# Two attentions that sum and weigh in one pass, and the front and feed-forward parts as one block

**Trace summary.** The page is one execution under the profiler, slowest core; times in us unless marked ns, Lnnn a source line. Parts: engine busy times, 40 slices in busy tenths (PEclk is TensorE's granted clock), DMA queues, the critical chain, the costliest instruction groups (busy, mean ns, idle before and its releaser), DMA issues. The chain is left out here.

```text
span 898.4 us, 11629 instructions
## 1 busy us (share of the span) xinstructions
PE 829.1 (92%) x3990; PEld 531.7 (59%) x3990; DVE 584.9 (65%) x1013; ACT 339.6 (38%) x578; POOL 236.8 (26%) x297
## 2 busy tenths in 40 slices
PE   7889999997989999998999898998888999999997
PEld 6634444443367778787888445875655665465444
DVE  3767777667548888884555723687557676766552
ACT  1546666665432222223332233431333333333410
POOL 3445554552012222211221002112212323231221
PEclk8989999998999999999999999999999999999999
DMA  8774444512022222223321670002331011110000
GB/s 209 255 232 162 170 167 167 176 36 94 1 69 79 93 93 94 93 74 120 136 93 47 241 281 1 1 1 51 88 122 36 19 30 48 47 27 22 12 12 24
DMA packets 34167, 83.64 MB, mean 93 GB/s; under 512 B 7170, under 2 KB 13188, under 8 KB 31012
## 3 DMA queue, kind: packets, MB, share of 16 engines
q1 hardware_dynamic: 31216, 79.34, 27.1%
q10 hardware_dynamic: 2900, 3.66, 1.4%
HBM read 65.54 MB, written 2.10 MB: 75 GB/s over the span
## 5 line engine op out<-in xcount | busy, mean ns | idle before, releaser
L485 DVE TENSOR_REDUCE mx<-ps 128x4 f32<-128x512 f32 x128 | 84.3, 686 | 41.2 <-PE ps L332 40.4
L865 POOL TENSOR_TENSOR RW<-RW,RB 128x1024 f32<-128x1024 f32 (+1 forms) x28 | 53.9, 1926 | 177.4 <-DMA RB<-in_base 177.4
L434 ACT ACTIVATE PT<-ps 128x512 f32<-128x512 f32 x128 | 73.6, 597 | 55.7 <-PE ps L353 55.2
L919 ACT ACTIVATE WH<-RB 128x1024 fp32r<-128x1024 f32 (+1 forms) x28 | 23.7, 848 | 146.7 <-DVE RB L929 107.0
L1771 ACT ACTIVATE PT<-ps 128x512 f32<-128x512 f32 x64 | 38.2, 596 | 99.3 <-PE ps L1589 99.2
L353 PE MATMUL ps<-Q,KB 128*128 128x512 f32 x128 | 67.0, 542 | 4.2 <-ACT Q L438 2.3
L332 PE MATMUL ps<-KB,Q 96*128 96x512 f32 x128 | 57.3, 464 | 11.5 <-DVE mx L485 7.0
L957 PE MATMUL ps<-XH,WH 128*128 128x512 f32 x208 | 65.3, 395 | 2.4 <-DVE WLO L932 2.0
L957 PE MATMUL ps<-XLO,WH 128*128 128x512 f32 x208 | 64.2, 390 | 0.0
L957 PE MATMUL ps<-XH,WLO 128*128 128x512 f32 x208 | 64.0, 389 | 0.0
L932 DVE TENSOR_TENSOR WLO<-RB,WH 128x1024 fp32r<-128x1024 f32 (+1 forms) x28 | 32.4, 1159 | 46.9 <-ACT WH L919 46.9
(11 more groups left out here) (321 smaller groups left out, 1802.0 us busy)
## 6 DMA issues: line engine op xcount, KB each, us to landing
SW<-in_w SPq DMA_DIRECT2D x7, 1536.0 KB, 6.7
SB<-in_base SPq DMA_DIRECT2D x7, 1536.0 KB, 9.9
Q<-QH SPq DMA_DIRECT2D x120, 64.0 KB, 2.0
RW<-in_w SPq DMA_DIRECT2D x14, 512.0 KB, 3.8
RB<-in_base SPq DMA_DIRECT2D x14, 512.0 KB, 4.6
Q<-QL SPq DMA_DIRECT2D x60, 64.0 KB, 2.0
RW<-in_w SPq DMA_DIRECT2D x14, 256.0 KB, 3.0
RB<-in_base SPq DMA_DIRECT2D x14, 256.0 KB, 3.3
```

The source lines that it names most:

```text
L434: nc.scalar.activation(s.PT[:, j % DEPTH, :], ps[:, 2 + j % 2, :], ACT.Exp, scale=SCALE).then_inc(exp_done, 1)
L485: nc.vector.tensor_reduce(s.mx[:, q, g, 0:HL], ps[:, j % 2, :].rearrange("p (h k) -> p h k", h=HL), AX.X, ALU.max).then_inc(s_taken, 1)
L865: self.nc.gpsimd.tensor_tensor(part(s.RW, first, p), part(s.RW, first, p), part(s.RB, first, p), ALU.subtract).then_inc(self.diff_done, 1)
```

**Old kernel.**

| what | value |
|---|---|
| time, median of 3 (lowest to highest) | 893.54 us (888.63 to 894.55) |
| profiled execution, own time | 900.17 us |
| its span in the profile | 898.4 us |
| busy in the span: PE, PEld | 829.1 us (92%), 531.7 us (59%) |
| busy in the span: DVE, ACT, POOL | 584.9 us (65%), 339.6 us (38%), 236.8 us (26%) |
| first attention, 90 to 118 us: PE, DVE, ACT busy of 28 us | 26.64, 20.85, 18.71 us |
| last slot and block end, 230 to 258 us: PE busy, granted clock | 23.14 of 28 us, 0.94 |
| second attention, 760 to 820 us: PE, DVE, ACT busy of 60 us | 57.49, 41.06, 21.84 us |

**Task.**

```python
# layer 0, attention over channels: 16 heads of 8 channels, keys and values are one projection
k = v = to_k(context) @ proj_k                  # 128 keys per sequence
p = softmax(q.T @ k / sqrt(8));  msg = p @ v    # per head
x = x + mlp2(relu(bn(mlp1(concat(x, merge(msg))))))
# layer 0, feed-forward: weights binarised around a base
w = base + mean(abs(w - base)) * sign(w - base)             # for w1, w3, w2
x = x + (silu(ln(x) @ w1.T) * (ln(x) @ w3.T)) @ w2.T
...
# layer 2, attention: 32 query heads of 16, 8 key heads
p = softmax(q @ k.T / sqrt(16));  x = x + (p @ v) @ Wo
```

**Modification.** VE's zeros of a head become ones in the columns of a partner head, so that one product gives the messages of one head and the sums of another; the heads go to two banks by halves, where sums and messages lie on swapped rows. ScalarE copies the second bank's low and high rows (by a factor of 1 or 0 for each row), VectorE adds the first bank's; the result is one tile of sums (dens) and one of messages (num). TensorE picks one row of each head's sums, turned (pick); VectorE inverts the few numbers and repeats them; TensorE turns them back (spread); VectorE multiplies. The second attention is changed alike. The front block and the feed-forward part become one block; in the front's last slot the turns come later, the first weights' sign and high part move behind it, and the first gate products go g, u for the first half of tokens before the last turn. Dequantisation of a later layer's weights begins one step later. The core of the diff:

```diff
     def pe_messages(pe, b, p, h):
         if h == 0:
             pe.wait_ge(ve_ready, b + 1)
+            pe.wait_ge(msg_done, 2 * b)
...
+        elif h == 2:
+            pe.wait_ge(halves_done, 2 * b)
         for g in range(4):
-            last = nc.tensor.matmul(ps[32 * g:32 * g + 32, PV, :], VE[:, p, g, h, :], s.PT[...], start=(h == 0), stop=(h == HL - 1))
+            last = nc.tensor.matmul(ps[32 * g:32 * g + 32, PV[h // 2], :], VE[:, p, g, h, :], s.PT[...], start=(h % 2 == 0), stop=(h % 2 == 1))
-    def pe_denominators(pe, b, p, h):
...
-            last = nc.tensor.matmul(ps[32 * g:32 * g + 32, DEN, :], s.ones_blk[HL][:, h, :], s.PT[:, (4 * h + g) % DEPTH, :], ...)
+    def pe_pick(pe, b):
+        pe.wait_ge(swapped_done, b + 1)
+        pe.wait_ge(halves_done, 2 * b + 2)
+        for c in range(4):
+            last = nc.tensor.matmul(ps[:, PV[1], 16 * c:16 * c + 16], s.dens[:, c * P:(c + 1) * P], s.pick[:, 0:16], start=True, stop=True)
+    def pe_spread(pe, b):
+        pe.wait_ge(rden_done, b + 1)
+        pe.wait_ge(num_done, b + 1)
+        for c in range(4):
+            last = nc.tensor.matmul(ps[:, PV[0], c * P:(c + 1) * P], s.rrep[:, c * P:(c + 1) * P], s.ident, start=True, stop=True)
+    def act_halves(act, b):
+        act.wait_ge(pv_done, (b + 1) * HL)
+        nc.scalar.activation(s.dens[:, :], ps[:, PV[1], :], ACT.Identity, scale=s.low_rows).then_inc(halves_done, 1)
+        nc.scalar.activation(s.num[:, :], ps[:, PV[1], :], ACT.Identity, scale=s.high_rows).then_inc(halves_done, 1)
     def dve_normalise(dve, b):
+        nc.vector.scalar_tensor_tensor(s.dens[:, :], ps[:, PV[0], :], s.high_rows, s.dens[:, :], ALU.mult, ALU.add).then_inc(swapped_done, 1)
+        nc.vector.scalar_tensor_tensor(s.num[:, :], ps[:, PV[0], :], s.low_rows, s.num[:, :], ALU.mult, ALU.add).then_inc(num_done, 1)
+    def dve_invert(dve, b):
+        nc.vector.reciprocal(s.rden[:, :], ps[:, PV[1], 0:64]).then_inc(inverted, 1)
+        nc.vector.tensor_copy(s.rrep (128x512), s.rden repeated 8 times).then_inc(rden_done, 1)
+    def dve_message(dve, b):
         for half in range(2):
-            nc.vector.reciprocal(s.rden[:, part], ps[:, DEN, part]).then_inc(rden_done, 1)
-            nc.vector.tensor_tensor(s.msg[:, part], ps[:, PV, part], s.rden[:, part], ALU.mult).then_inc(msg_done, 1)
+            nc.vector.tensor_tensor(s.msg[:, part], ps[:, PV[0], part], s.num[:, part], ALU.mult).then_inc(msg_done, 1)
...
# TensorE's slot of the first attention
-                    if j == 0 and tail:
-                        pe_mlp_x(pe, b - 1, 0)
+                    elif j == 3 and tail:
+                        pe_pick(pe, b - 1)
                     elif j == 5 and tail:
+                        pe_spread(pe, b - 1)
+                    elif j == 7 and tail:
                         pe_mlp_message(pe, b - 1, 0)
...
+                pe_messages(pe, b, p, 3)
+                if next_scores:
+                    pe_mlp_x(pe, b, 0)
# ScalarE's slot
                     act_exp(act, b, j)
+                    if j == 0 and has_before(b, 1):
+                        act_halves(act, b - 1)
# one block: every engine's queue goes on
             mlp(NB - 1)
-            ffn.pe_turn(pe, 6)
+            ffn.program_pe(pe)
# second attention, TensorE
+                if C:
+                    pe_pick(pe, b - 1)
                 if core:
                     pe_turned(pe, b, 1)
                 if D_:
                     pe_turn(pe, "D", b - 2)
+                if C:
+                    pe_spread(pe, b - 1)
                 if core:
                     pe_turned(pe, b, 2)
+                if D_:
+                    pe_attend(pe, b - 2)
                 if C:
                     pe_merge(pe, b - 1)
```

More of the change, by code:

```diff
@@ L230, in channel_attention @@
                   (s.wk0, t["wk0"]), (s.bk0_row[0:1, :], t["bk0_row"])]
[L231 to L232 removed]
+    const_loads = [(s.ident, t["ident"]), (s.neg[96:128], t["neg4"]), (s.pick[:, :], t["pick"])]
+    late_loads = [(s.wm0, t["wm0"]), (s.w1m0, t["w1m0"]), (s.w1x0, t["w1x0"]), (s.w2_0, t["w2_0"]), (s.mask2, t["mask2"])]
     KEYS, CONST, LATE = 16 * len(keys_loads), 16 * len(const_loads), 16 * len(late_loads)
@@ L582, in _ @@
             pool.wait_ge(s.ones_ready, CONSTANTS)
+            for h in range(HL):
+                at = 8 * (h ^ 2)
+                nc.gpsimd.memset(s.VE[:, :, :, h, at:at + 8], 1.0).then_inc(ve_ones, 1)
             pool_rstd(pool, 0, 1)
@@ L601, in _ @@
             fe.pool_rstd(pool, NB - 2, 0)
+            ffn.program_pool(pool)
+            for handle in s.current + [fe.stats, fe.moments, fe.eps_added, fe.rstd]:
+                pool.sem_clear(handle)
         @block.tensor
@@ L735, in slot @@
                     if not has_after(b, 1):
[L736 to L741, removed]
+                        if j in (7, 9, 11, 13, 15):
+                            ffn.act_take(act, (j - 7) // 2)
                     if j == 3 and has_after(b, 2):
                         act_queries(act, b + 2, p)
-                    elif j == 6 and has_before(b, 1):
+                    elif j == 8 and has_before(b, 1):
                         act_relu(act, b - 1, 0)
@@ L752, in _ @@
                 slot(b, b % 2)
+            act_halves(act, NB - 1)
+            ffn.act_sign(act, 0, 0, 0)
             ffn.act_take(act, 5)
+            ffn.act_high(act, 0, 0, 0)
             for h in range(2):
@@ L786, in last_slot @@
                     ffn.dve_normalise(dve, k)
+                    if k == 1:
+                        dve_invert(dve, b - 1)
+                    if k == 1:
+                        dve_message(dve, b - 1)
                     if k:
@@ L808, in slot @@
                     return
+                if has_before(b, 1):
+                    dve_invert(dve, b - 1)
                 for j in range(J):
@@ L829, in _ @@
             dve_normalise(dve, NB - 1)
+            dve_invert(dve, NB - 1)
             ffn.dve_normalise(dve, 6)
+            dve_message(dve, NB - 1)
+            ffn.dve_low(dve, 0, 0, 0)
             ffn.dve_split(dve, 6)
             dve_add(dve, NB - 1)
+            ffn.program_dve(dve)
+    fe.mbase += NB
 class Ffn:
@@ L925, in dve_weights, with dve_multiply @@
     def dve_weights(self, dve, first, j, p):
-        s, part, n, v = self.s, self.part, self.step(first, j), self.nc.vector
+        self.dve_multiply(dve, first, j, p)
+        self.dve_low(dve, first, j, p)
+    def dve_multiply(self, dve, first, j, p):
+        s, n, v = self.s, self.step(first, j), self.nc.vector
         dve.wait_ge(self.sign_done, n + 1)
@@ L930, in dve_weights, with dve_low @@
         last.then_inc(self.wp_done, 1)
+    def dve_low(self, dve, first, j, p):
+        s, part, n, v = self.s, self.part, self.step(first, j), self.nc.vector
         dve.wait_ge(self.whi_done, n + 1)
@@ L936, in pe_gate_up_first @@
         pe.wait_ge(self.wlo_done, 1)
-        for h in range(2):
-            if h:
[L939 to L947, removed]
+        for h, m, ready in ((0, 0, self.g_ready), (0, 1, self.u_ready), (1, 0, self.g_ready), (1, 1, self.u_ready)):
+            if (h, m) == (0, 1):
+                self.pe_turn(pe, NB - 1)
+            elif (h, m) == (1, 0):
+                pe.wait_ge(self.xlo_done, NB)
+            for c in range(DC):
+                for k, (w, x) in enumerate(((s.WH, s.XH), (s.WH, s.XLO), (s.WLO, s.XH))):
+                    last = nc.tensor.matmul(s.ps[:, 2 * m + h, :], w[:, 0, m, c * P:(c + 1) * P], x[:, c, 4 * h:4 * h + 4, :].rearrange("p b t -> p (b t)"),
+                                            start=(c == 0 and k == 0), stop=(c == DC - 1 and k == 2))
+            if h:
+                last.then_inc(ready, 1)
     def pe_gate_up(self, pe, j, p):
@@ L993, in pe_down @@
             last.then_inc(self.o_ready, 1)
[L995 to L1030, removed]
-                        self.pe_gate_up_first(pe)
-                slots(pe, gate_up, I)
-                slots(pe, lambda j, p: self.pe_down(pe, j, p), I)
-            @block.scalar
-            def _(act):
-                dq.load(act)
-                self.act_take(act, NB - 1)
-                def gate(j, p):
-                    if has_after(j, 1, I):
-                        self.act_weights(act, 0, j + 1, 1 - p)
-                    else:
-                        self.act_weights(act, 2, 0, 0)
-                    self.act_silu(act, j, p)
-                slots(act, gate, I)
-                self.act_split_hidden(act, 0, 0)
-                ahead = [[(s.cols1[:, :], t["cols1"]), (s.wq1, t["wq1"])], [(s.wk1, t["wk1"])]]
-                def down(j, p):
-                    if has_after(j, 1, I):
-                        self.act_weights(act, 2, j + 1, 1 - p)
-                        self.act_split_hidden(act, j + 1, 1 - p)
-                    if not has_before(j, 2):
-                        if j:
-                            act.wait_ge(s.dq_added, DQ_UNITS)
-                        for to, of in ahead[j]:
```

(199 more changed lines are left out.)

91 lines of the change are left out of this document (46 added, 45 removed).

**Predicted.** TensorE was taken to bound both attentions. From 893.5 us, 23 us less TensorE work, 8 us new waits, 4 us fewer waits for maxima and 3 us from merged blocks gave 872 us; predicted 873 us, range 859 to 887.

**Outcome.** Run time went up by 4.3%.

| | before | after |
|---|---|---|
| time, median | 894.04 us (4 runs) | 933.39 us (4 runs, 931.46 to 937.75) |
| ratio after to before, 95% interval | | 1.0431 (1.0385 to 1.0477) |
| profiled execution: own time, span | 900.17 us, 898.4 us | 937.75 us, 935.8 us |
| first gate product of the feed-forward part starts at | 253.7 us | 279.2 us |
| first transposed product of the second attention starts at | 644.0 us | 670.1 us |

The kernel became 4.3% slower, where 2.3% faster was forecast. By the traces the 37.4 us of the spans divide so: 25.5 us in the front block, 0.6 us between, 11.3 us in the last block. In the front block all of it lies in the steady slots: from the first turn of maxima after slot 0 to the last one, six slots, it is 145.6 us before (64.5 to 210.1) and 172.5 us after (64.3 to 236.8). From there to the first gate product it is 43.6 and 42.4 us.

What follows compares the result with a forecast made beforehand.

Steps and rivals of the forecast that it cites:

- The products with ones go, 54 us; pick and spread cost 1.9 us a batch; TensorE gains 23 us: Both attentions, TensorE: removing products with ones saves 54 us, new narrow products cost 31 us over sixteen batches, leaving some 23.
- New waits of 0.5 to 1 us a slot, 8 us in all; the pick lies far enough behind: Division chain: ScalarE's two copies delay the fourth transposed product, 0.5 to 1 us a slot, 8 us overall; pick unaffected.
- VectorE is relieved, so the scores wait 4 us less for maxima: VectorE drops the 512-wide reciprocals, so of the 7.0 us that scores wait for a maximum, 4 us come back.
- The second attention gains 2 us: Second attention, TensorE: 17.2 us of products with ones removed against 15.5 us of new products, 2 us gained.
- The merged blocks give 3 us: Where front and feed-forward blocks meet: without a block end, the first gate products avoid idling and slow running, 3 us off.
- The rival: pick and spread wait 1.5 us each, 914 us: TensorE: a batch pays 1.9 + 3.0 us, 78 us against 54 removed, ending near 914; slower by over 1%: chance 0.05.

**Why the prediction was wrong.**

**The main cause.** In the first attention the copy that repeats the reciprocals from SBUF to SBUF is held while GpSimd subtracts weights. It takes up to 2.90 us instead of 0.43 and ends 0.28 to 0.29 us after the subtraction in six slots. TensorE's products that turn the reciprocals back (the spread) wait 12.4 us for it in these slots, and TensorE runs partly at its lower clock behind each of the six held copies (in one slot a granted clock of 0.67 over 5 us). Letting the copy read PSUM instead took the time from 933.4 to 910.1 us; cutting the subtraction into six pieces, with the copy untouched, took it to 910.3 us. Two edits on different engines that share only this contention give the same 23 us back, of 39 us by which the kernel got slower. The second loss is the second attention: with its block put back alone, the time was 923.7 us, 9.7 less.

The Trainium skill, on its page "SBUF — State Buffer" (section "SBUF: two separate sides"), says that VectorE and GpSimd share one pair of SBUF ports as an exclusive lock, taken by a VectorE operation in a two-port mode, with the loser blocked for the whole instruction. The trace agrees: 2.89 us for 0.43, ending 0.29 us behind GpSimd. The Trainium skill, on its page "VectorE: DVE Perf Modes" (section "The perf-mode tier table"), lists a float32 copy within SBUF at double rate and has any PSUM operand drop a tier. The trace agrees, with 0.43 us from SBUF and 0.69 from PSUM for 512 columns.

**What the prediction said, step by step.**

- *The products with ones go, 54 us; pick and spread cost 1.9 us a batch; TensorE gains 23 us.* The price of the new products was near: at full clock a steady slot shows 0.96 us for the pick and 1.16 for the spread, 2.1 us together. The gain was mis-sized. With the copy reading PSUM, TensorE was busy for 22.05 us in a slot at full clock and for 23.13 before, 1.1 us less, where 36.9 / 8 - 1.9 gives 2.7, and the slot grew all the same, from 24.25 to 25.34 us. The busy times of groups overlap: in that slot of the kernel before the groups, shown below, add up to 31.7 us, and TensorE was busy for 23.1. In the kernel as changed the spread ran partly at half clock, 15.1 us in eight batches, and TensorE's busy time over the whole span rose from 829.1 to 843.2 us.
- *New waits of 0.5 to 1 us a slot, 8 us in all; the pick lies far enough behind.* This is the step that failed. What it priced, transposed products that wait because ScalarE copies in between, came near: 0.7 us in the slot shown, and 7.6 us for 1.4 in the first attention (in the second it fell, from 6.1 to 2.9). The copy that repeats the reciprocals was not priced at all, nor asked what GpSimd does at that moment: in the six slots in which it was held, the spread waited 12.4 us for it. The pick did lie far enough behind in the steady slots, but in the first attention's last batch it waited 4.5 us, and in the second attention 4.0 us in two batches.
- *VectorE is relieved, so the scores wait 4 us less for maxima.* Wrong in sign: that wait went from 7.0 to 9.6 us, and to 11.4 with the copy reading PSUM; the turn of the maxima waits 7.2 us for 2.0. VectorE has less work in the division, but by the trace it stands idle for 4.25 us in a slot until ScalarE delivers, so the maxima begin later.
- *The second attention gains 2 us.* It lost 11.3 us in the traces, 9.7 in the times. The sum was taken over TensorE's busy time alone. In steady slots it came out level (145.8 us for 145.9 in five slots). In the first slot, where there is no other work between the links, the chain from ScalarE to VectorE, TensorE and back stood open: 8.2 us for 3.6; the rest of the loss lies in the last two slots and behind them.
- *The merged blocks give 3 us.* The first gate product no longer waits, and those behind it run at 0.39 to 0.40 us, where eight had taken 0.63. But a wait moved: the last turn of tokens, now among the gate products, waits 2.5 us at 285.0 us, and the products behind it take 0.63 us again. From the last turn of maxima to the first transposed product of the second attention it is 433.3 us for 433.9, 0.6 us less.
- *The rival: pick and spread wait 1.5 us each, 914 us.* It named the right place, without the mechanism, and any slowdown had a chance of one in twenty: in the first attention the spread waited 1.7 us a batch and the pick 0.6. Its own terms give 893.5 + 78 - 54 = 917.5 us; near 914 it comes only with the 3 us of the merged blocks taken off.

TensorE's groups in that slot of the kernel before, from 113.26 to 137.51 us (busy us, mean ns; idle before):

```profile
L353 PE MATMUL ps<-Q,KB 128*128 128x512 f32 x16 | 8.2, 530 | 0.3 <-ACT Q L438 0.2
L332 PE MATMUL ps<-KB,Q 96*128 96x512 f32 x16 | 7.0, 450 | 0.4 <-DVE mx L485 0.4
L363 PE MATMUL ps<-PT,ones 128*32 128x512 f32 x32 | 4.4, 604 | 0.0
L370 PE MATMUL ps<-PT,VE 128*32 128x512 f32 x32 | 4.4, 598 | 0.0
L389 PE MATMUL ps<-msg,weff 128*128 128x256 f32 x8 | 2.1, 379 | 0.0
L394 PE MATMUL ps<-H,w 128*128 128x512 f32 x4 | 2.0, 592 | 0.0
L382 PE MATMUL ps<-XN,w1x 128*128 128x512 f32 x4 | 2.0, 591 | 0.0
L291 PE MATMUL ps<-XN,wq 128*128 128x512 f32 x2 | 1.0, 592 | 0.0
L341 PE MATMUL ps<-ident_bf,m 128*32 128x128 bf16 x5 | 0.6, 223 | 0.7 <-DVE m L491 0.7
```

The kernel before held a warning. Its own timeline, of the second attention, has the same operation and shape twice within six microseconds:

```profile
743.05 2.32 POOL L2053 TENSOR_TENSOR KB<-KP,mask 96x256 fp32r<-96x256 f32 x4
...
744.77 0.88 DVE L1925 TENSOR_SCALAR hidden_weights<-X,be_mv,be_rstd 128x512 f32<-128x512 f32 x1
...
750.12 0.45 DVE L1925 TENSOR_SCALAR hidden_weights<-X,be_mv,be_rstd 128x512 f32<-128x512 f32 x1
```

The slow one ends at 745.65, 0.28 us behind GpSimd's 745.37. A spread of 0.45 to 0.90 us in one form, with a median of 0.55, was the sign to look for.

**Wait and clock.** The six steady slots of the first attention, read from the three traces, separate the two:

| six steady slots | before | as changed | copy reads PSUM |
|---|---|---|---|
| length | 145.6 us | 172.5 us | 155.0 us |
| TensorE busy | 139.0 us | 145.3 us | 135.3 us |
| TensorE idle | 6.6 us | 27.2 us | 19.7 us |
| granted clock | 0.99 | 0.90 | 0.97 |

Of the 17.5 us that the copy's other source gave back here, 10.0 are busy time for the same products, at a higher granted clock, and 7.5 idle time. The 9.4 us that stay over the kernel before are 13.1 us more idle and 3.7 us less busy time. With the copy reading PSUM, TensorE's waits there are, with those of the kernel before in brackets: the turn of the maxima 7.2 us (1.7), the scores' maxima 5.3 (2.4), the transposed products' wait for the exponentials that free their bank 5.3 (0.5), the spread 1.7 (none). So the missing gain has two parts, a saving smaller than forecast and new waits that use it up.

**What stays open.** The waits in this table are read from traces; no run took one of them away alone. That overlap of groups is why the saving was small is read from one slot and was not tried. The first and the last slots of the second attention were only read, not changed by themselves.

**What to carry to other kernels.**

Before putting a float32 copy within SBUF on VectorE into a chain that TensorE waits for, look at what GpSimd does at that time of the slot: a 0.43 us copy was held for up to 2.5 us by a 6.7 us subtraction, and reading from PSUM (0.69 us) or cutting GpSimd's operation into pieces freed it. Replacing busy time on the bound engine by a chain that goes through three engines pays only where each link is covered by other work; price every link, at its place in the queue, and the slots at the start and the end by themselves. A group's busy time is not what its removal gives: compare the groups' sum with the engine's busy time first (31.7 and 23.1 us in a slot here). A wait on TensorE costs more than its length when products behind it run at the lower clock, as in the table above.

**What the runs showed of the hardware.**

- VectorE operations were held or not by form. Beside GpSimd's 6.7 us subtraction the copy with both ends in SBUF was held (2.89 us for 0.43), while the statistics over one SBUF operand (0.68 us) and an operation with one operand in PSUM (0.75 us) were not; the same copy out of PSUM took 0.69 us each time. In the kernel before, a scalar operation with both ends in SBUF took 0.88 us beside GpSimd, for 0.55 in the median.
- The held copies ended 0.28 to 0.29 us after GpSimd's operation, as did the slow scalar operation of the kernel before, 0.28 us.
- GpSimd's pieces of 128x512 took 1.31 us each, 53.3 us busy for 42, against 47.0 us for seven whole operations.
- Behind waits of 2.1 and 2.5 us for the held copy, the eight spread products took 2.07 us at a granted clock of 0.50; behind 0.35 us, with the copy reading PSUM, 1.16 us at full clock. Behind 0.80 us, with the subtraction in pieces, they took 1.90 us at 0.56 in one slot and 1.16 us at full clock in two, so this one wait's length does not tell the clock by itself.
